# Three experts instead of two over all tokens, the dense units before and behind the sparse ones, the second norm by quarters

**Profile.** The page is one execution under the profiler, slowest core; times in us unless marked ns, Lnnn a source line. Parts: engine busy times, 40 slices in busy tenths (PEclk is TensorE's granted clock), DMA queues, the critical chain, the costliest instruction groups (busy, mean ns, idle before and its releaser), DMA issues.

```text
span 170.8 us, 2952 instructions
## 1 busy us (share of the span) xinstructions
PE 135.8 (80%) x924; PEld 117.0 (69%) x924; DVE 111.5 (65%) x372; ACT 72.0 (42%) x198; POOL 77.4 (45%) x85
## 2 busy tenths in 40 slices
PE   7897999998899878999999998899999997000000
PEld 2685998896549635888889898799999997000000
DVE  0247889988595799745668658576656655061991
ACT  3455665630971859524333452254434331000063
POOL 8149100000800000477777777664777777740500
PEclk9999999999999999999999999999999999755555
DMA  4999999300000006011121111110011111448016
GB/s 130 323 365 389 391 338 417 140 4 0 0 0 6 0 0 265 10 48 35 28 66 50 37 50 42 41 35 20 31 42 50 46 45 46 131 174 232 15 49 197
DMA packets 11422, 18.31 MB, mean 107 GB/s; under 512 B 1666, under 2 KB 6660, under 8 KB 11152
## 3 DMA queue, kind: packets, MB, share of 16 engines
q1 hardware_dynamic: 9344, 14.69, 24.9%
q0 software_dynamic: 1920, 3.24, 6.5%
q10 hardware_dynamic: 144, 0.21, 0.5%
HBM read 12.73 MB, written 6.24 MB: 111 GB/s over the span
## 4 chain that ended last, share of the span: by engine, by line
PE 67%; DVE 15%; ACT 5%; issue 4%; DMA 4%; POOL 2%; ACTq 0%; SPq 0%; DVEq 0%; POOLq 0%
PE bank L701 15%; PE bank L685 9%; PE bank L687 9%; PE bank L686 9%; PE bank L436 3%; DMA x2g<-sum_d 3%; PE bank L466 3%; PE bank L475 3%; ACT x2g L830 2%; PE bank L494 2%; PE bank L428 2%; PE bank L444 2%; POOL sum_d L956 2%; PE bank L712 2%; DVE stats L1382 2%
## 5 line engine op out<-in xcount | busy, mean ns | idle before, releaser
L945 POOL DMA_INDIRECT xe<-x_d,gidx x30 | 30.8, 1025 | 32.3 <-DVE gidx L1343 23.4
L956 POOL DMA_INDIRECT sum_d<-x,idx x30 | 29.7, 989 | 12.1 <-issue 7.6
L701 PE MATMUL bank<-W,hT 128*128 128x128 f32 x248 | 30.9, 275 | 1.2 <-DVE hT L1192 0.7
L701 PEld LDWEIGHTS bank<-W,hT 128*128 128x128 f32 x248 | 29.8, 191 | 2.0 <-DVE hT L1192 1.0
L1192 DVE TENSOR_TENSOR hT<-bank,gel 128x512 f32<-128x512 f32 (+2 forms) x40 | 22.7, 570 | 12.4 <-PE bank L687 9.1
L865 ACT ACTIVATE gel<-bank 128x512 f32<-128x512 f32 (+2 forms) x40 | 19.9, 501 | 24.5 <-PE bank L687 23.5
L685 PE MATMUL bank<-xeTh,W1h 128*128 128x384 f32 (+1 forms) x48 | 15.9, 331 | 0.0
L936 POOL TENSOR_SCALAR x<-r,mv,rs 128x128 f32<-128x128 f32 x4 | 3.5, 890 | 26.0 <-DVE nmr L1075 26.0
L686 PE MATMUL bank<-xeTl,W1h 128*128 128x384 f32 (+1 forms) x48 | 14.9, 311 | 0.0
L687 PE MATMUL bank<-xeTh,W1l 128*128 128x384 f32 (+1 forms) x48 | 14.9, 310 | 0.0
L685 PE MATMUL bank<-x2Th,W1h 128*128 128x512 f32 x32 | 13.2, 414 | 0.3 <-DVE x2Tl L1283 0.3
(11 more groups left out here) (192 smaller groups left out, 286.9 us busy)
## 6 DMA issues: line engine op xcount, KB each, us to landing
W<-in_w SPq DMA_DIRECT2D x1, 2048.0 KB, 14.1
sum_d<-xe SPq DMA_DIRECT2D x1, 2048.0 KB, 20.7
x_d<-x2g SPq DMA_DIRECT2D x4, 276.0 KB, 2.1
xT<-in_xt SPq DMA_DIRECT2D x4, 256.0 KB, 4.8
ctxT<-in_ctxt SPq DMA_DIRECT2D x1, 1024.0 KB, 7.0
ctxT<-sum_d SPq DMA_DIRECT2D x2, 512.0 KB, 4.3
x2g<-sum_d SPq DMA_DIRECT2D x4, 256.0 KB, 4.8
out<-xT SPq DMA_DIRECT2D x4, 256.0 KB, 2.3
```

What stands on the lines that cost most here:

```text
L701: last = nc.tensor.matmul(pY[u % 2][:, t, :], hT[:, u % NH, c, P * t:P * (t + 1)], W2[:, e, c, :], start=(c == 0), stop=(c == 1))
L945: nc.gpsimd.indirect_dma_start(xe[:, s, b, :], None, x2_d[:, :], bass.IndirectOffsetOnAxis(ap=gidx[:, NBLK * s + b:NBLK * s + b + 1], axis=0),
L956: nc.gpsimd.indirect_dma_start(sum_d[:, :], bass.IndirectOffsetOnAxis(ap=idx[:, s, b:b + 1], axis=0), ye[s // 3][:, s % 3, b, :], None, bo ...
```

**Timings so far.**

| | us |
| --- | --- |
| time, median of 3 runs (lowest, highest) | 172.8 (172.51, 173.44) |
| the profiled execution's own time | 172.64 |
| span of that execution | 170.8 |
| TensorE busy in the span | 135.8 |
| VectorE busy | 111.5 |
| GpSimd busy | 77.4 |
| ScalarE busy | 72.0 |
| TensorE's share of the chain that ended last | 67% |

**Reference program.**

```python
x = layernorm(x + attn(x))
x = layernorm(x + xattn(x, ctx, ctx))
# ffn, N = 2048 tokens, E = 8 experts, K = 2, cap = 640 rows of each expert
top_v, top_i = top_k(x @ Wg.T, 2); gates = softmax(top_v)
pos = place of each (token, choice) in its expert's list; keep = pos < cap
h1, h2 = split(rows_of_expert @ W1[e])           # 128 -> 2 x 256
y = (gelu(h1) * h2) @ W2[e]                      # 256 -> 128
x = layernorm(x + sum over the two choices of gate * y, where kept)
```

**Patch.** Expert 2 is dense too, which makes twelve dense units of four tiles and ten sparse units. Six dense units (groups 0 and 1) run first, then the sparse ones, then the other six (groups 2 and 3). The squares carry the division by the width and the epsilon in their scale and bias, and GpSimd raises each group's sums to the power -0.5 as soon as they are there; norms, transposes and Gelus of the first groups stand between the squares of the later ones. The one-hot rows of group 3 and the weighting of the one-hot columns move from VectorE to GpSimd, and the inverse moves behind the second `down`. `down` follows its `up` by one unit throughout. Sums are added to the accumulator of a group under the last dense units; for group 3 the lower sum and the residual row are the base of the first accumulation. The third norm takes its scale from GpSimd's power, in the order groups 0 and 1, group 3, group 2. The reload of `upper` goes into the tile `x` and no longer into the tile of the normed rows.

```diff
-DENSE = 2
+DENSE = 3
+EARLY = 2
...
 def units():
 
-    dense = [(e, 4 * g, 4) for g in range(NT // 4) for e in range(DENSE)]
+    def dense(groups):
+        return [(e, 4 * g, 4) for g in groups for e in range(DENSE)]
+
     sparse = [(e, b0, n) for e in range(DENSE, E) for b0, n in ((0, 3), (3, 2))]
-    return dense, sparse
+    return dense(range(EARLY)), sparse, dense(range(EARLY, NT // 4))
 
 
...
+            keep_warm(2, bank[0])
+            turn_x2(0)
             ranks()
-            keep_warm(14, bank[0])
-            turn_x2(0)
-            keep_warm(4, bank[0])
-            inverse(range(0, 4), 1)
+            keep_warm(3, bank[0])
             up(0)
-            for g in range(1, 4):
-                inverse(range(4 * g, 4 * g + 4), g + 1)
-            turn_x2(1)
-            for u in range(1, len(dense)):
-                up(u)
-                if u == 3:
+            for u in range(1, len(every)):
+                if u == 2:
+                    turn_x2(1)
+                if u == 4:
                     turn_x2(2)
-                if u == 5:
+                if u == NF + 1:
                     turn_x2(3)
-                if u >= DLAG:
-                    down(u - DLAG)
-            n = len(dense)
-            turn_xe(n)
-            down(n - 2)
-            down(n - 1)
-            for u in range(n, len(every)):
-                if u + 1 < len(every):
+                if is_sparse(u + 1):
                     turn_xe(u + 1)
                 up(u)
-                if u == n:
-                    down(u)
-                if u > n + 1:
-                    down(u - 1)
+                down(u - 1)
+                if u == 2:
+                    inverse()
             down(len(every) - 1)
...
-            def inverse(tiles, n):
-
-                if tiles[0] == 0:
-                    pe.wait_ge(x2_set[3], 1)
-                    pe.wait_ge(cols_ready, 1)
-                pe.wait_ge(rows_ready, n)
-                for t in tiles:
+            def inverse():
+
+                pe.wait_ge(x2_set[3], 1)
+                pe.wait_ge(cols_ready, 1)
+                pe.wait_ge(rows_ready, 3)
+                pe.wait_ge(rows_pool, 1)
+                for t in range(NT):
                     for k in range(2):
                         last = nc.tensor.matmul(pidx, hot_row[:, t, k, :], hot_col[:, t, k, :], start=(t == 0 and k == 0),
                                                 stop=(t == NT - 1 and k == 1), skip_group_check=True)
-                if tiles[-1] == NT - 1:
-                    last.then_inc(inverse_raw, 1)
...
             def squares(g):
 
                 act.wait_ge(O_raw[g], 1)
+                if g == 0:
+                    act.wait_ge(power_set, 2)
                 for t in range(4):
-                    last = nc.scalar.activation(x2g[:, 4 * g + t, 0:D], pr2[g][:, t, :], ACT.Square, accum_out=ssq[:, 4 * g + t:4 * g + t + 1])
+                    last = nc.scalar.activation(x2g[:, 4 * g + t, 0:D], pr2[g][:, t, :], ACT.Square, bias=eps_root[:, 0:1], scale=float(D) ** -0.5,
+                                                accum_out=ssq[:, 4 * g + t:4 * g + t + 1])
                 last.then_inc(squared, 1)
 
             def norm2(g):
 
-                act.wait_ge(x2_scale, 1)
+                act.wait_ge(x2_scale, g + 1)
                 for t in range(4):
                     last = nc.scalar.activation(x2g[:, 4 * g + t, 0:D], pr2[g][:, t, :], ACT.Copy, scale=rs[:, 4 * g + t:4 * g + t + 1])
                 last.then_inc(x2_set[g], 1)
...
-            for g in range(4):
-                squares(g)
+            squares(0)
+            squares(1)
+            norm2(0)
+            squares(2)
+            high_x2T(0)
+            squares(3)
+            norm2(1)
+            gelu(0, (0,))
             gates()
-            norm2(0)
+            norm2(2)
+            gelu(0, (1,))
             norm2(3)
-            high_x2T(0)
-            norm2(1)
-            norm2(2)
-            gelu(0)
+            gelu(1)
             high_x2T(1)
-            gelu(1)
-            gelu(2)
-            gelu(3)
-            high_x2T(2)
-            for u in range(4, len(dense)):
-                gelu(u)
-                high_w1(u - 2)
-                if u == 5:
+            for u in range(2, len(every)):
+                if u == 4:
+                    high_x2T(2)
+                if u == NF + 1:
                     high_x2T(3)
-            n = len(dense)
-            copy_xe(n)
-            high_w1(6)
-            high_w1(7)
-            for u in range(n, len(every)):
-                if u + 1 < len(every):
+                if is_sparse(u + 1):
                     copy_xe(u + 1)
                 gelu(u)
-            for g in range(4):
-                norm(lambda t: res[:, t, :], range(4 * g + NORM3_DVE[g], 4 * g + 4), norm3_ready, g // 2 + 1, out_act)
+                if u + 1 < E:
+                    high_w1(u + 1)
+            norm3(range(0, 8), 1, out_set)
+            norm3(range(14, 16), 2, out_set)
...
+            def scale_x2(g):
+
+                pool.wait_ge(squared, g + 1)
+                nc.gpsimd.tensor_tensor(rs[:, 4 * g:4 * g + 4], ssq[:, 4 * g:4 * g + 4], power[:, 0:4], ALU.pow
+                                        ).then_inc(x2_scale, 1)
+
+            def weigh_cols():
+
+                pool.wait_ge(ld_tok, 16)
+                pool.wait_ge(cols_set, 1)
+                hot = hot_col[:, :, :, :].rearrange("p t k c -> p (t k) c")
+                nc.gpsimd.tensor_tensor(hot, hot, tok16[:, :, :], ALU.mult).then_inc(cols_ready, 1)
+
+            def rows(t0):
+
+                for t in range(t0, t0 + 4):
+                    for k in range(2):
+                        last = nc.gpsimd.tensor_scalar(hot_row[:, t, k, :], neg16[:, :], nrow[:, t, k:k + 1], None, ALU.is_equal)
+                last.then_inc(rows_pool, 1)
+
+            def scale_out(t0, t1, n):
+
+                pool.wait_ge(var3_set, n)
+                order.done(nc.gpsimd.tensor_scalar(var[:, t0:t1], mv[:, t0:t1, 1:2].rearrange("p t o -> p (t o)"), LN_EPS, None,
+                                                   ALU.add))
+                nc.gpsimd.tensor_tensor(rs[:, t0:t1], var[:, t0:t1], power[:, 0:t1 - t0], ALU.pow).then_inc(scale3, 1)
+
             norm1(2)
-            pool.wait_ge(sums_begun, 16)
+            for g in range(4):
+                scale_x2(g)
+            pool.wait_ge(rows_known, 1)
+            rows(12)
+            weigh_cols()
+            pool.wait_ge(sums_begun, 32)
             pool.wait_ge(gidx_ready, 1)
             pool.wait_ge(x2_stored, 64)
-            for u in range(len(dense), len(every)):
+            for u in range(NF, NF + NS):
                 gather(u)
-            for u in range(len(dense), len(every)):
+            for u in range(NF, NF + NS):
                 add_rows(u)
 
-            for g in (2, 3):
+            pool.wait_ge(ld_lower[1], 16)
+            nc.gpsimd.tensor_tensor(lower[:, 12:16, :], lower[:, 12:16, :], x2g[:, 12:16, 0:D], ALU.add).then_inc(base_ready, 1)
+            for g in range(3):
                 pool.wait_ge(lower_summed, g + 1)
                 pool.wait_ge(ld_upper[g], 16)
                 nc.gpsimd.tensor_tensor(r[:, 4 * g:4 * g + 4, :], r[:, 4 * g:4 * g + 4, :],
-                                        higher[:, 4 * g:4 * g + 4, :], ALU.add).then_inc(summed_pool, 1)
+                                        higher[:, 4 * g:4 * g + 4, :], ALU.add).then_inc(summed, 1)
+            scale_out(0, 8, 1)
+            scale_out(12, 16, 2)
+            scale_out(8, 12, 3)
...
+                if e == 0 and t0 == 12:
+                    dve.wait_ge(base_ready, 1)
                 if u >= 1:
 
                     dve.wait_ge(ye_taken, u)
                 for t in range(n):
                     j = t0 + t
-                    base = x2g[:, j, 0:D] if e == 0 else dacc[:, j, :]
+                    base = dacc[:, j, :] if e > 0 else lower[:, j, :] if t0 == 12 else x2g[:, j, 0:D]
...
             spread_scores()
+            split_w1(2)
             dve.wait_ge(og_raw, 1)
             order.done(pick(0, pog))
             order.done(stt(lg[:, :, :], oh[:, :, 0, :], LOW, pog, ALU.mult, ALU.add))
...
             tt(m16[:, :, :], oh[:, :, 0, :], oh[:, :, 1, :], ALU.add).then_inc(pair_ready, 1)
             gd_n = order.mark(tt(gd[:, :], best[:, 1, :], best[:, 0, :], ALU.subtract))
             tt(x2g[:, :, D + E + 1], code[:, 0, :], code[:, 1, :], ALU.min).then_inc(code_set, 1)
-            side_n, half_n = slots_and_scale()
+            tt(side[:, :, :], oh[:, :, 1, :], oh[:, :, 0, :], ALU.subtract)
+            dve.wait_ge(pair_ready, 1)
+            ts(half[:, :, :], m16[:, :, :], 0.5, None, ALU.mult).then_inc(side_set, 1)
+            split_x2T(0)
+            slots()
             cols()
-            gates(side_n, half_n)
+            logit_steps()
+            gating(0)
             rows(0)
-            weigh_cols()
-            split_x2T(0)
```

(208 more changed lines are left out.)

77 lines of the change are left out of this document (34 added, 43 removed).

**Forecast.** Bounds: TensorE nearly gapless through its units, then only scatters, reloads and third norm. TensorE's end, 144.2 - 5 + 1.5 + 12 = 152.5 us, plus some 12 of tail gives span 164.7, time 166.5 us, range 163.5 to 170.5.

**Effect.** Change in run time: -2.9%.

The changed kernel takes 167.89 us (median of four runs, 167.55 to 169.03) against 172.88 us before (four runs, 172.51 to 173.44): 0.9713 of the time, interval 0.9663 to 0.9762, 5.0 us less.

The account below looks back on a forecast made before the run.

Parts of the forecast that it names:

- GpSimd's chain: Indirect transfers: gathers start near 77 us; fifty put the reload near 145, its data near 151, under the last dense units.
- The start: Before the first dense matmul: quartered squares, first norm, transposes and splits bring it from 65.66 to about 60.6 us, 5 less.
- The stalls: On TensorE after the early start: some 1.5 us return while ScalarE has squares, norms and tanh between the first Gelus.
- The middle: TensorE's units: four dense more at 4.6 us and two sparse fewer at 3.2 us each add 12 us.
- The tail: After TensorE's last unit: some 12 us stay for last accumulation, two groups' statistics, GpSimd power, ten ScalarE norms, store.
- The way to be slower: GpSimd-built rows and Gelu/tanh table loads delay inverse and gathers by 8 us or more: about 174 us; slower 0.06.

**Why the prediction was right, and where it was off.**

The forecast was 166.5 us, the median measured 167.89 us.

**Main cause.** The kernel became faster because six dense units now run while GpSimd issues the rest of its scatters and the sums are reloaded. The time behind TensorE's last matmul fell from 26.5 to 14.9 us. That is paid with 10.9 us more of TensorE between first and last unit, and the remainder, with 2.9 us from an earlier start, is the gain: 3.6 us between the profiled spans, 5.0 us between the medians. What follows the last scatter did not become shorter: from its issue to the end of the span it took 20.1 us before (150.72 to 170.8) and takes 24.3 us now (142.92 to 167.2). Along GpSimd's chain the sum is the same: the first gather comes 7.5 us later, from there to the last scatter it takes 64.9 us in place of 80.2, and 4.2 us are added behind it. Each half of the change alone is a loss: with the new order but two dense experts the kernel took 181.06 us, with three dense experts but all their units ahead of the sparse ones 181.71 us, against 172.57 us for the kernel before on the same chip.

**The start** was forecast at 60.6 us for the first dense matmul, 5 us sooner. It came at 62.80. Of the 2.2 us, 1.15 lie ahead of the first square (56.12 for 54.97 us). Six more profiles, of the changed kernel and of its variants with the same order up to there, had it between 54.95 and 56.18 us, so most of this may be a difference between executions and not the change; with one profile of the kernel before that stays open. Eight squares with scale and bias took 2.75 us where 2 were forecast from those without a bias. The early start counts in full: with all sixteen squares ahead of the first norm the first dense matmul came 2.8 us later, counted from the first square, and the kernel took 171.16 us, 3.05 more than the changed kernel measured beside it (168.11 us).

**The stalls**, 1.5 us by the forecast, are nearly absent: 0.40 us of waiting for the one-hot rows, and TensorE busy for 89.10 of 89.50 us. The norms, the tanh and the first Gelus fit between the units.

**The middle** was forecast as four dense units of 4.6 us more and two sparse ones of 3.2 us fewer, 12 us. TensorE's busy time in it grew by 11.7 us (77.40 to 89.10), so the units cost about as forecast; the gaps in it shrank by 0.8 us (1.22 to 0.40), and the stretch grew by 10.9 us. Together with the stalls that did not come, this made the stretch 2.6 us shorter than forecast. That and the start, 2.2 us late, nearly cancelled: TensorE ended at 152.3 us. Its end was hit by luck. The forecast's own terms, 144.2 - 5 + 1.5 + 12, add up to 152.7 us and not to the 152.5 written there; the span of 164.7 us goes with 152.7.

**GpSimd's chain**: first gather near 77, reload near 145, data near 151 us by the forecast. Measured were 78.02, 147.10 and 152.3 us, in a second profile of the same kernel 77.61 and 144.69 us, and there the data were in time. That the data arrive under the last dense units was right, and so was that both chains meet: without the five scatters of expert 3 the kernel took 167.62 us, without 24 of its late matmuls 167.82 us, 0.5 and 0.3 us less than the 168.11 us of the changed kernel beside them, and both within its scatter of about 1 us.

**The tail** is the term that was mis-sized: "some 12" us behind TensorE's last matmul, measured 14.9 (14.4 in the second profile). The forecast let the last accumulation follow the last `down` at once and counted the statistics of two groups behind it. In VectorE's program the upper sums of group 3 and the statistics of groups 0 and 1 stand ahead of that accumulation, and VectorE worked in that order: the accumulation starts at 155.77 us, 3.5 us behind the last `down`. From there to the end it took 11.4 us, near the 12 of the forecast. The profiled span lies 2.5 us over the forecast 164.7 us, and as TensorE ended when it should, all of it is in this tail. The median lies only 1.4 us over the forecast 166.5 us, because the profiled execution, 169.03 us, was the longest of the four. What another order in that tail would be worth was not run.

**The way to be slower** that the forecast named, GpSimd's rows and table loads holding back the inverse, did not come. GpSimd ended its part of the one-hot work at 70.32 + 2.74 = 73.06 us, before the inverse at 75.87 us, which waited for VectorE's last rows instead. No table load came between the Gelus and the tanh.

**What to carry to other kernels.**

When a chain of small indirect transfers and a busy TensorE stand one behind the other, look for work that needs neither, hold it back, and lay it over the end of the transfers; here moving an expert from sparse to dense made TensorE's work longer and the kernel shorter, but only with its units in the right place. Size the exchange so that both chains arrive together, and check it by shortening each alone: when neither moves the end and each time the trace shows the other chain at their meeting point, what is left is the shared tail behind it. When a forecast adds up such a tail, it should go through the program of the engine that works in order: what stands ahead of the last step there counts, even if the last step's data are ready.

**What the runs showed of the hardware.**

- The tanh between two Gelus needed no table load. ScalarE's timeline in the changed kernel:

```profile
52.43 1.28 ACT L825 ACT_TABLE_LOAD   x1
...
64.08 0.77 ACT L873 ACTIVATE gel<-bank 128x512 f32<-128x512 f32 x1
65.01 0.22 ACT L865 ACTIVATE th<-gd 128x16 f32<-128x16 f32 x1 [0.17 <-DVE gd L1272]
...
66.14 0.61 ACT L873 ACTIVATE gel<-bank 128x512 f32<-128x512 f32 x1
```

The one load of this stretch takes 1.28 us at 52.43 us, when ScalarE had nothing else to do, and squares, copies, Gelus and the tanh at 65.01 us run behind it without another. In the kernel before, the load stood between the last norm, which ended at 64.24 + 2.23 = 66.47 us, and the first Gelu at 67.78 us, 1.31 us in all, so the longer figure does not show here.

- A VectorE addition of 128x512 took 1.19 and 1.24 us in two profiles of the changed kernel, where an addition of GpSimd ran beside it for all or part of that time, and 0.69 us without the scatters of expert 3, where GpSimd had finished its additions at 149.50 + 1.28 = 150.78 us and VectorE started at 151.09 us. The Trainium skill, page "GPSIMD Engine Reference", section "Specifications", says that GpSimd shares its SBUF interfaces with VectorE and contends with VectorE instructions of two SBUF inputs. These rows agree with that.

- From the last scatter's issue to the reload that waits for it, one execution of the changed kernel took 147.10 - 142.92 = 4.2 us and another 144.69 - 142.52 = 2.2 us. That alone decides which chain ends last here. Of the six other profiles, of the kernel before and of the variants, five have 2.2 to 2.3 us and the one with all squares first 3.8 us. Why it differs was not tried.

- With all sixteen squares ahead of the first norm, TensorE had no work from 59 to 61 us; the granted clock fell to 0.50 (the lower of its two levels, 1.2 GHz) between 63 and 65 us, with matmuls already running again, and was back at 1.00 from 67 us on. The changed kernel, with transposes and the rank matmuls in that stretch, kept 1.00 from 59 to 67 us.
